# Two of eight channel groups convolved by TensorE, FFN channel pairs interleaved, and VectorE's 128x4 operations moved

## The diff under test

Groups 6 and 7 instead of group 7 alone are convolved by TensorE; the first of the two convolutions is placed between the first and second contraction of the step. The hidden buffers hold two groups interleaved element by element, so the values of a token in two neighbouring groups are adjacent; SiLU writes them with a step of two elements, and the reduction of `find_top` reads pairs. Of VectorE's small 128x4 operations two go to GpSimd (`root`), one to GpSimd (`quantise`), one is replaced by a 257th column that holds the clip value and by a factor that ScalarE applies (`round_up`), and those of `hidden_scale` now write to or read from a PSUM bank.

```diff
-VC = HC - 1
+VC = HC - 2
-        xn = sb("xn", [P, TT, D], F32)
+        xn_clip = sb("xn_clip", [P, TT, D + 1], F32)
+        xn = xn_clip[:, :, 0:D]
...
-        hid_q = [y_norm[:, :, :, :].rearrange("p r t d -> p (r t d)").bitcast(F16).rearrange("p (c t) -> p c t", t=T),
-                 sb("hid_q", [P, HC, T], F16)[:, :, :]]
-        token_levels = hid_q[1].rearrange("p c t -> p (c t)").bitcast(BF16).rearrange("p (t b m) -> p t b m", b=B, m=P)
+        hid_pairs = [hid[:, r, :, :].rearrange("p c t -> p (c t)").rearrange("p (q t j) -> p q t j", t=T, j=2) for r in range(2)]
+        hid_q = [y_norm[:, :, :, :].rearrange("p r t d -> p (r t d)").bitcast(F16).rearrange("p (q t j) -> p q t j", t=T, j=2),
+                 sb("hid_q", [P, HC // 2, T, 2], F16)[:, :, :, :]]
+        token_levels = hid_q[1].rearrange("p q t j -> p (q t j)").bitcast(BF16).rearrange("p (t b m) -> p t b m", b=B, m=P)
         o_copy = sb("o_copy", [P, TT, D], F32)
-        tap_diag = sb("tap_diag", [P, 3, P], F32)
-
-        p_copy = k_blk[:, :, :, :].rearrange("p c h l -> p (c h l)")
+        tap_diag = [sb("tap_diag", [P, 3, P], F32)[:, :, :], r2[:, 0:3 * P].rearrange("p (k m) -> p k m", m=P)]
+
+        p_copy = [k_blk[:, :, :, :].rearrange("p c h l -> p (c h l)"), r1[:, :]]
...
@@ TensorE
-                if c == 3:
-                    wait(pe, s["silu_ready"], 5 * b)
+                if c in (2, 3):
+                    wait(pe, s["silu_ready"], 5 * b - 3 + c)
                 else:
-                    wait(pe, s["tap_right"], VC * b + (c - 3 if c > 3 else c - 2))
+                    wait(pe, s["tap_right"], VC * b + (c - 3 if c > 3 else c - 1))
...
-            def convolve(b):
-
-                pe.wait_ge(s["p_copied"], b + 1)
-                o = bank[VC % 4]
-                nc.tensor.matmul(o[:, :], tap_diag[:, 1, :], p_copy[:, :], start=True, stop=False)
-                nc.tensor.matmul(o[:, 1:T], tap_diag[:, 0, :], p_copy[:, 0:T - 1], start=False, stop=False)
-                nc.tensor.matmul(o[:, 0:T - 1], tap_diag[:, 2, :], p_copy[:, 1:T],
-                                 start=False, stop=True).then_inc(s["conv_psum"], 1)
+            def convolve(b, n):
+
+                pe.wait_ge(s["p_copied"], 2 * b + n + 1)
+                o, d, p = bank[(VC + n) % 4], tap_diag[n], p_copy[n]
+                nc.tensor.matmul(o[:, :], d[:, 1, :], p[:, :], start=True, stop=False)
+                nc.tensor.matmul(o[:, 1:T], d[:, 0, :], p[:, 0:T - 1], start=False, stop=False)
+                nc.tensor.matmul(o[:, 0:T - 1], d[:, 2, :], p[:, 1:T], start=False, stop=True).then_inc(s["conv_psum"], 1)
...
-                pe.wait_ge(s["hs_chain"], 3 * b + 2)
+                pe.wait_ge(s["hs_chain"], 3 * b + 3)
...
-                    mm = nc.tensor.matmul(o, hid_q[r][:, c, t * P:(t + 1) * P], w2t[:, c, :],
+                    mm = nc.tensor.matmul(o, hid_q[r][:, c // 2, t * P:(t + 1) * P, c % 2], w2t[:, c, :],
...
                 contract(i, par, 0)
+                if live[2]:
+                    convolve(i + 2, 0)
                 contract(i, par, 1)
                 for c in range(2):
                     if live[3]:
                         expand(i + 3, c)
                 if live[2]:
-                    convolve(i + 2)
+                    convolve(i + 2, 1)
                 contract(i, par, 2)
                 contract(i, par, 3)
...
@@ ScalarE
             def round_up(b, t):
 
-                act.wait_ge(s["qs_chain"], 3 * b + 3)
-                wait(act, s["xq_ready"], TT * b)
+                if t == 0:
+                    act.wait_ge(s["inv_ready"], b + 1)
+                    nc.scalar.activation(st[:, 11, :], st[:, 9, :], ACT.Copy, scale=QMAX).then_inc(s["qs_ready"], 1)
+                    wait(act, s["xq_ready"], TT * b)
+                    act.wait_ge(s["qs_ready"], b + 1)
+                    act.sem_inc(s["rows_gate"], 1)
                 nc.scalar.activation(xr[:, t, :], xn[:, t, :], ACT.Identity, bias=round_col[:, :],
                                      scale=st[:, 11, t:t + 1]).then_inc(s["xr_ready"], 1)
...
-                if 2 * q + 1 == VC:
-                    act.wait_ge(s["p_psum"], HC * (b + 1))
-                    nc.scalar.activation(p_copy[:, :], bank[VC % 4][:, :], ACT.Copy).then_inc(s["p_copied"], 1)
+                if 2 * q == VC:
+                    for n in range(2):
+                        act.wait_ge(s["p_psum"], HC * b + VC + n + 1)
+                        nc.scalar.activation(p_copy[n], bank[(VC + n) % 4][:, :], ACT.Copy).then_inc(s["p_copied"], 1)
...
-                n = min(2, VC - 2 * q)
-                nc.scalar.activation(hid[:, r, 2 * q:2 * q + n, :].rearrange("p c t -> p (c t)"),
-                                     pre[:, k:k + n, :].rearrange("p c t -> p (c t)"), ACT.Silu).then_inc(s["silu_ready"], 1)
-                if n == 1:
-                    act.wait_ge(s["conv_psum"], b + 1)
-                    nc.scalar.activation(hid[:, r, VC, :], bank[VC % 4][:, :], ACT.Silu,
-                                         bias=cb[:, VC:HC]).then_inc(s["silu_ready"], 1)
+                if 2 * q < VC:
+                    nc.scalar.activation(hid_pairs[r][:, q, :, :].rearrange("p t j -> p j t"),
+                                         pre[:, k:k + 2, :], ACT.Silu).then_inc(s["silu_ready"], 1)
+                else:
+                    for n in range(2):
+                        act.wait_ge(s["conv_psum"], 2 * b + n + 1)
+                        nc.scalar.activation(hid_pairs[r][:, q, :, n], bank[(VC + n) % 4][:, :], ACT.Silu,
+                                             bias=cb[:, VC + n:VC + n + 1]).then_inc(s["silu_ready"], 1)
...
@@ GpSimd
+            nc.gpsimd.memset(xn_clip[:, :, D:D + 1], CLIP).then_inc(s["set_up"], 1)
...
             def root(b):
 
-                pool.wait_ge(s["var_ready"], 2 * b + 2)
+                pool.wait_ge(s["st_chain"], TT * b + TT)
+                pool.sem_inc(s["root_gate"], 1)
+                nc.gpsimd.tensor_scalar(st[:, 7, :], moments[:, :, 0], -1.0, None, ALU.mult).then_inc(s["rstd_ready"], 1)
+                nc.gpsimd.tensor_scalar(st[:, 4, :], moments[:, :, 1], LN_EPS, None, ALU.add).then_inc(s["rstd_ready"], 1)
+                pool.wait_ge(s["rstd_ready"], 4 * b + 2)
                 nc.gpsimd.tensor_tensor(st[:, 5, :], st[:, 4, :], minus_half[:, :], ALU.pow).then_inc(s["rstd_ready"], 1)
-                pool.wait_ge(s["rstd_ready"], 2 * b + 1)
+                pool.wait_ge(s["rstd_ready"], 4 * b + 3)
                 nc.gpsimd.tensor_tensor(st[:, 6, :], st[:, 7, :], st[:, 5, :], ALU.mult).then_inc(s["rstd_ready"], 1)
 
             def quantise(b):
 
+                pool.wait_ge(s["xn_max"], b + 1)
+                pool.sem_inc(s["quantise_gate"], 1)
+                nc.gpsimd.tensor_scalar(st[:, 10, :], st[:, 8, :], LIFT / QMAX, None, ALU.mult).then_inc(s["xq_scale"], 1)
                 pool.wait_ge(s["xr_ready"], TT * b + TT)
+                pool.wait_ge(s["xq_scale"], b + 1)
                 wait(pool, s["x_lo_ready"], b)
                 pool.sem_inc(s["quantise_gate"], 1)
                 for t in range(TT):
...
 
                 pool.wait_ge(s["hs_ready"], b + 1)
-                v = hid[:, r, 2 * q:2 * q + 2, :]
-                nc.gpsimd.tensor_tensor(v, v, hscale[:, :].unsqueeze(1).broadcast_to([P, 2, T]),
+                v = hid_pairs[r][:, q, :, :]
+                nc.gpsimd.tensor_tensor(v, v, hscale[:, :].unsqueeze(2).broadcast_to([P, T, 2]),
                                         ALU.mult).then_inc(s["scaled"], 1)
...
@@ VectorE
                 dve.wait_ge(s["stats_ready"], TT * b + TT)
+                wait(dve, s["rstd_ready"], 4 * b)
                 dve.sem_inc(s["stats_gate"], 1)
                 for t in range(TT):
                     V.bn_aggr(moments[:, t, :], stats[:, t, :]).then_inc(s["st_chain"], 1)
-                dve.wait_ge(s["st_chain"], TT * b + TT)
-                V.tensor_scalar(st[:, 7, :], moments[:, :, 0], -1.0, None, ALU.mult).then_inc(s["var_ready"], 1)
-                V.tensor_scalar(st[:, 4, :], moments[:, :, 1], LN_EPS, None, ALU.add).then_inc(s["var_ready"], 1)
 
...
             def find_amax(b):
 
                 dve.wait_ge(s["xn_ready"], TT * b + TT)
-                V.tensor_reduce(st[:, 8, :], xn[:, :, :], AX_X, ALU.max, apply_absolute_value=True).then_inc(s["xn_max"], 1)
+                dve.wait_ge(s["set_up"], 9)
+                wait(dve, s["xq_scale"], b)
+                V.tensor_reduce(st[:, 8, :], xn_clip[:, :, :], AX_X, ALU.max, apply_absolute_value=True).then_inc(s["xn_max"], 1)
                 dve.wait_ge(s["xn_max"], b + 1)
-                V.tensor_scalar(st[:, 9, :], st[:, 8, :], CLIP, 1.0 / QMAX, ALU.max, ALU.mult).then_inc(s["qs_chain"], 1)
-                dve.wait_ge(s["qs_chain"], 3 * b + 1)
-                V.reciprocal(st[:, 11, :], st[:, 9, :]).then_inc(s["qs_chain"], 1)
```

(45 more changed lines are left out.)

## The computation

```python
h = _L0_tok_ref(x, level_emb)                      # 0.15 * level_emb[levels], 32 levels
h = h + _L0_attn_ref(_layernorm(h), w_attn, w_proj)     # causal, 16 heads of 16
h = h + _L0_ffn_ref(_layernorm(h), w1, conv_w, conv_b, w2)

def act_quant(x):                                  # per token
    scale = 127.0 / jnp.clip(jnp.max(jnp.abs(x), axis=-1, keepdims=True), 1e-05)
    return jnp.clip(jnp.round(x * scale), -128, 127) / scale
def bit_linear(x, w):                              # forward value
    return jnp.einsum('bsd,hd->bsh', act_quant(x), weight_quant(w))   # ternary weights
def _L0_ffn_ref(x, w1, conv_w, conv_b, w2):
    h = bit_linear(x, w1)
    h = depthwise_conv1d(h, conv_w, conv_b)        # 3 taps along the 512 tokens, per channel
    return bit_linear(silu(h), w2)
```

## Where the time went without the edit

| | value |
|---|---|
| median of three runs | 348.31 us |
| profiled execution | 351.92 us, span 350.1 us |
| busy: TensorE matmul, VectorE, ScalarE, GpSimd | 261.1, 302.6, 189.3, 207.1 us |
| of 20 us at 80 to 100 us (attention): the same four | 17.70, 16.78, 13.44, 13.91 us |
| of 20 us at 240 to 260 us (FFN): the same four | 16.39, 19.86, 11.95, 15.60 us |
| chain that ended last | VectorE 56%, TensorE 16%, issue 14%, ScalarE 9%, GpSimd 2% |
| VectorE's statistics of one sequence end | at 84.68, the next at 98.77 us |
| starts of `find_top` (L1172) from 209 us on | 209.3, 232.6, 253.9, 277.2, 298.4, 319.4 us |
| reciprocal of 128x4 on VectorE (L1093) | 0.18 us on average |

### One profiled run, no edit

The page is one execution under the profiler, slowest core; times in us unless marked ns, Lnnn a source line. Parts: engine busy times, 40 slices in busy tenths (PEclk is TensorE's granted clock), DMA queues, the critical chain, the costliest instruction groups (busy, mean ns, idle before and its releaser), DMA issues.

```text
span 350.1 us, 4470 instructions
## 1 busy us (share of the span) xinstructions
PE 261.1 (75%) x1327; PEld 165.8 (47%) x1337; DVE 302.6 (86%) x462; ACT 189.3 (54%) x312; POOL 207.1 (59%) x146
## 2 busy tenths in 40 slices
PE   2748799988989979699194695695966959656545
PEld 1612577766666756564151352353533525433433
DVE  4677958898888977677969999999999999999793
ACT  3407235756675579399487266375663666734010
POOL 3003152596796977616378494964949648499090
PEclk9956569999999999789679698998998978989586
DMA  7400000020201202020200020100101001010103
GB/s 244 169 0 1 2 0 0 2 61 3 61 18 42 60 0 62 0 62 1 61 0 0 0 62 0 60 1 2 60 0 60 0 0 60 0 61 2 60 0 120
DMA packets 22208, 12.20 MB, mean 35 GB/s; under 512 B 17216, under 2 KB 21568, under 8 KB 21936
## 3 DMA queue, kind: packets, MB, share of 16 engines
q1 hardware_dynamic: 22192, 12.01, 11.6%
HBM read 3.62 MB, written 4.19 MB: 22 GB/s over the span
## 4 chain that ended last, share of the span: by engine, by line
DVE 56%; PE 16%; issue 14%; ACT 9%; POOL 2%; DMA 1%; DVEq 1%; SPq 1%; ACTq 0%; POOLq 0%
DVE top L1172 12%; DVE pre L1165 7%; DVE pre L1158 6%; DVE hid_q L1211 6%; PE bank L339 4%; ACT xr L626 4%; DVE row_max L1045 3%; DVE stats L1077 3%; DVE y_norm L1211 3%; DVE st L1091 2%; DVE st L1089 2%; PE bank L325 2%; DVE ht L1178 1%; DMA wa<-in_w_attn 1%; ACT hid L718 1%
## 5 line engine op out<-in xcount | busy, mean ns | idle before, releaser
L889 POOL TENSOR_TENSOR hid<-hid,hscale 128x1024 f32<-128x1024 f32 x30 | 77.5, 2603 | 13.6 <-ACT hscale L729 13.6
L434 PE MATMUL bank<-xs_t,w1t 128*128 128x512 f16 (+1 forms) x256 | 69.4, 421 | 3.5 <-DVE pre L1165 1.7
L830 POOL TENSOR_TENSOR hid<-hid,count 128x1024 f32<-128x1024 f32 x16 | 37.5, 2360 | 37.9 <-ACT hid L600 37.9
L1172 DVE TENSOR_REDUCE top<-hid 128x512 f32<-128x4096 f32 x8 | 57.7, 7214 | 0.3 <-ACT hid L722 0.3
L718 ACT ACTIVATE hid<-pre 128x1024 f32<-128x1024 f32 (+1 forms) x32 | 30.7, 960 | 39.7 <-DVE pre L1165 27.0
L882 POOL TENSOR_TENSOR pre<-pre,side 128x511 f32<-128x511 f32 x16 | 22.7, 1420 | 42.1 <-DVE pre L1165 42.0
L434 PEld LDWEIGHTS bank<-xs_t,w1t 128*128 128x128 f16 x256 | 26.0, 105 | 36.2 <-issue 10.5
L689 ACT ACTIVATE pre<-bank,cb,cws 128x512 f32<-128x512 f32 x56 | 41.9, 778 | 1.1 <-PE bank L434 0.3
L339 PE MATMUL bank<-v_blk,hid 128*128 128x68 f32 x256 | 36.4, 303 | 7.3 <-DVE y_norm L1064 7.2
L1165 DVE SCALAR_TENSOR_TENSOR pre<-bank,cws,pre 128x511 f32<-128x511 f32 x56 | 39.6, 743 | 0.6
L339 PEld LDWEIGHTS bank<-v_blk,hid 128*128 128x128 f32 x256 | 34.9, 217 | 10.7 <-DVE y_norm L1064 10.2
(11 more groups left out here) (141 smaller groups left out, 513.2 us busy)
## 6 DMA issues: line engine op xcount, KB each, us to landing
out<-h SPq DMA_DIRECT2D x7, 512.0 KB, 2.9
hid<-in_w SPq DMA_DIRECT2D x2, 1024.0 KB, 7.8
wa<-in_w_attn SPq DMA_DIRECT2D x1, 768.0 KB, 4.9
out<-h SPq DMA_DIRECT2D x2, 256.0 KB, 2.2
wp<-in_w_proj SPq DMA_DIRECT2D x1, 256.0 KB, 9.0
emb<-in_emb SPq DMA_DIRECT2D x1, 128.0 KB, 2.2
r<-in_ck SPq DMA_DIRECT2D x2, 64.0 KB, 2.2
xs_t<-x_parts SPq DMA_TRANSPOSE x8, 3.6
```

The source lines that it names most:

```text
L434: mm = nc.tensor.matmul(bank[c % 4][:, :], w1t[:, j, c * P:(c + 1) * P], x_block(b, a * DC + j), start=(j == 0 and a == 0), stop=(j == DC ...
L830: nc.gpsimd.tensor_tensor(e, e, count[:, r:r + 1, :].broadcast_to([P, 2, T]), ALU.mult).then_inc(s["weighted"], 1)
L889: nc.gpsimd.tensor_tensor(v, v, hscale[:, :].unsqueeze(1).broadcast_to([P, 2, T]), ALU.mult).then_inc(s["scaled"], 1)
L1172: V.tensor_reduce(top[:, :], hid[:, r, :, :].rearrange("p c t -> p t c"), AX_X, ALU.max, apply_absolute_value=True).then_inc(s["top_ready" ...
```

## Forecast, written ahead of the run

VectorE was taken to bound both stages; minus 8 us in the attention, 6 us over six FFN batches and 2.4 us at the tail made minus 16 us: 332 us, 8 times in 10 between 319 and 345 us.

## Measured

Run time went down by 0.66%.

The changed kernel takes 346.6 us (median of 20 runs, 343.24 to 347.56) against 348.83 us (20 runs, 345.04 to 351.75): a ratio of 0.9934, 95% interval 0.9906 to 0.9962. That is 0.7% faster where 4.7% was forecast.

A forecast was written before the change was run, and what follows sets the result against it.

The forecast's parts named there:

- the FFN batch of about 21 us: FFN: each batch takes about 21 us instead of 22.1 us on average, minus 6 us over six batches.
- TensorE's chain: FFN, last rounding to last SiLU: 6.4 us before; a second convolution adds 2.57 us, about 10 us with the SiLU.
- The attention: Attention: two tiny 128x4 operations leave VectorE, counted as 1.4 us over some 5.5 repetitions, minus 8 us.
- The reduction over pairs: FFN: the large reduction falls from 7.24 to 4.8 us with pairs adjacent, minus 2.4 us per batch.
- The stall that passes to the rounding: FFN hidden scale: the 2.11 us operation becomes short, but its stall passes to the rounding behind it.
- The way to the other side: FFN: reduction stays 7.2 us or two-element steps slow others; batch about 23.7 us, total 352 us; chance of slower 0.09.
- The average before: FFN batch before the change: 21.2 and 23.3 us alternately, 22.1 us on average.
- The tail: Kernel's tail: the shorter reduction lies bare on the chain, minus 2.4 us.

## Review

### Why the prediction was wrong

332 us was forecast and 346.6 us measured, against 348.83 us before. The direction was right and the gain was a seventh of the one forecast; all of it came from the attention, while the FFN part, forecast to gain, cost some 5 us. The step that failed is the FFN batch of about 21 us, summed from 11 us up to VectorE's last rounding and 10 us of TensorE's chain behind it: the first allowed for one stall and the second for no loss of clock, and they measured 12.4 and 11.4 us. The main cause: an FFN step (from one start of the large reduction to the next) became longer, 23.8 us instead of 22.3, because VectorE's two roundings of the scaled hidden values wait behind GpSimd and take 5.0 us instead of 1.3 in each of the four steps read, and because TensorE, idle for 2.9 us meanwhile, then runs the first part of the chain, which the second convolution lengthens, at the lower clock. Moving one GpSimd operation, the residual addition, behind its three scalings shortened the pair of roundings to 1.3 us, the step to 19.1 us and the kernel to 322.7 us, with everything else of the change in place.

The same move made on the kernel before gave 340.4 us. With GpSimd's order changed on both sides the change is thus worth 17.7 us, where 16 were forecast; in the two profiled executions it gains 8.8 us up to the third reduction, 6.8 us over the next five steps and 3.7 us behind the last reduction, where 8, 6 and 2.4 us were forecast. So the forecast's terms were about right for a kernel in which GpSimd doesn't hold the roundings up.

- The attention: right. 8 us were forecast from two 128x4 operations of 0.84 and 1.67 us that leave VectorE. With that part of the change alone the kernel took 340.3 us, 7.6 us less than before in the same runs, and the step fell from 14.1 to 12.6 us.
- The reduction over pairs: right. 4.8 us were estimated and 4.42 us measured, 1.08 ns an element instead of 1.77. The Trainium skill, "Vector Engine (DVE) Microarchitecture Reference", section "Measured stream behaviour on trn2", says that a port keeps its full rate only when adjacent elements come in runs of two words or more, with 1.05 ns a column for such runs and 1.73 when every element of one source hops, measured for an operation with two sources; the traces of before and after, with one source, agree within 3%.
- The stall that passes to the rounding: right in kind, too small in size. The forecast took 11 us from the reduction's start to the last rounding, with one stall before the pair of roundings; it measured 12.4 us, because both roundings stalled, one behind the residual addition and one behind the first scaling. Before, in the steps of 21.2 us, both roundings had passed in a gap of 0.5 us that GpSimd had between the two. In the changed kernel the gap is 0.14 us. With the scale's operations put back into SBUF the sum of stall and roundings was 5.33 us instead of 5.22 us and the kernel took 345.7 us: that part of the change moved a wait and gained nothing. The Trainium skill, "SBUF — State Buffer", section "Who interferes with whom", states that VectorE in a two-port mode and GpSimd take a shared port pair for a whole instruction and the other one blocks; the traces agree, each rounding ending 0.5 us after a GpSimd operation of 2.4 us.
- TensorE's chain: the term that was too small. Two contractions, two expansions, two convolutions and the SiLU were put at 10 us, all at full clock; they took 11.4 us, since after the wait of 2.93 us the granted clock was 0.64 over 4.8 us and the first convolution took 4.2 instead of 2.57 us. With 20 useless matmuls in that wait the part measured 9.7 us, the step 22.1 us and the kernel 336.1 us: 1.7 us a step. The forecast had no term for the clock, and the trace of before gave no sign of one in the row that the forecast read: there 16 matmuls behind a wait of 3.10 us took 1.92 us. The low clock was elsewhere before: behind TensorE's waits of 2.9 to 3.4 us for the reduction it was 0.58 to 0.61 over some 4 us, where TensorE doesn't set the step. In the changed kernel the shorter reduction leaves no such wait, and the low clock came behind the roundings, where it does; that the one moved the other is not shown.
- The two terms together: 12.4 + 11.4 us instead of 11 + 10. Behind the third reduction four steps of 23.8 us and one of 22.2 us came to 117.5 us, where five of 21 are 105: 12.5 us of the 14.6 us between 332 and 346.6 us.
- What the second convolution is worth: the two tap operations that it takes off VectorE are 1.5 us. On the kernel before, it alone made 348.1 us into 360.6 us. In the changed kernel, going back to one convolution gave 323.9 us. The forecast had its length (2.57 us) right; it set the reduction's gain against it and still counted the batch as shorter than before, with no loss of clock behind the wait.
- The way to the other side: a batch of about 23.7 us was named, and the step did come to 23.8 us, but for none of the reasons given, so the agreement is luck. The reduction did get faster, TensorE's weight loads behind the interleave took 98 to 105 ns (98 to 104 before), GpSimd's scaling 2.37 us on average (2.60 before; 2.13 and 2.37 where nothing holds it up), and ScalarE's SiLU of two groups 1.15 us (1.07 before). Its 352 us is also 2 us more than the forecast's own terms give: 8 us off and 1.6 us on for each of six batches make about 350 us.
- The average before: the forecast says 22.1 us, but the five steps between the starts that it had (209.3 to 319.4 us) average 22.0, and the four that are compared here 22.3.
- The tail: 2.4 us were forecast; in the profiled executions the last reduction's start to the end took 26.8 us instead of 30.7, 3.9 us less.

### What to carry to other kernels

When a small VectorE operation is long only because another engine holds it up, look at which operation stands behind it: it inherits the wait, and the remedy is the order of the other engine's work. Here moving one operation of GpSimd took the changed kernel from 346.6 to 322.7 us, more than the whole attention part gained (7.6 us), and fitting it into GpSimd's own waiting time, with one convolution instead of two, made it 307.9 us, 12% less than before. In a pipelined step write down the parts in series, here VectorE up to the last rounding and TensorE from there to the next reduction, and count work that is moved to TensorE in the part where it lands and at the clock that TensorE has after its wait.

### What was not expected of the hardware

- Useless matmuls made the kernel faster: 20 of them, 2.35 us in a wait of 2.9 us, took the time from 346.6 to 336.1 us. What exactly lowers the clock is not settled here: on the kernel with the second convolution alone TensorE waited 3.16 us and the convolution behind the wait still ran at full clock (1.02 us a pair); the kernel before waited 3.10 us and ran 16 matmuls behind it in 1.92 us.
- Whether two roundings pass between two GpSimd operations turned on a gap of 0.14 us against 0.5 to 0.9 us. Without the interleave the reduction was 2.8 us longer in each of eight batches, and the kernel only 5.6 us; in the step read the roundings gave back 1.9 us of it and TensorE's clock 1.8 us.
